# Two of the four expert-row scatters of each round moved behind the residual sum

**Profiler page.** The page is one execution under the profiler, slowest core; times in us unless marked ns, Lnnn a source line. Parts: engine busy times, 40 slices in busy tenths (PEclk is TensorE's granted clock), DMA queues, the critical chain, the costliest instruction groups (busy, mean ns, idle before and its releaser), DMA issues.

```text
span 733.3 us, 14448 instructions
## 1 busy us (share of the span) xinstructions
PE 586.1 (80%) x3889; PEld 447.2 (61%) x3889; DVE 527.9 (72%) x1557; ACT 487.0 (66%) x904; POOL 493.5 (67%) x571
## 2 busy tenths in 40 slices
PE   2589999788798887996885799769999999999300
PEld 1357666666566665664653577558888888888200
DVE  6267889888788698787884467737777777777364
ACT  3337887777668575775565787658888888888100
POOL 4624546878868778685788557756778788887800
PEclk9969999999989899898998599989999999999755
DMA  4998998797977889777825456998777787877089
GB/s 109 106 125 131 151 144 148 117 135 144 161 134 103 143 139 144 119 108 120 138 76 149 142 177 200 226 263 239 246 229 242 238 244 247 241 235 223 24 356 330
DMA packets 107569, 127.31 MB, mean 174 GB/s; under 512 B 19949, under 2 KB 86009, under 8 KB 106496
## 3 DMA queue, kind: packets, MB, share of 16 engines
q1 hardware_dynamic: 89600, 105.34, 67.8%
q0 software_dynamic: 9088, 16.94, 7.6%
q10 hardware_dynamic: 8832, 4.46, 2.1%
HBM read 69.26 MB, written 33.72 MB: 140 GB/s over the span
## 4 chain that ended last, share of the span: by engine, by line
PE 39%; POOL 13%; DMA 12%; issue 9%; DVE 5%; ACT 5%; SPq 2%; ACTq 1%; POOLq 0%; DVEq 0%
POOL slots L583 7%; DMA slots<-y_row,slot_idx 5%; PE ps_max L939 4%; PE ps_max L940 4%; PE ps_max L941 4%; DMA probs<-comb 3%; DMA probs<-slots 3%; PE ps_st L824 3%; PE ps_av L842 2%; PE ps_max L812 2%; PE ps_proj L992 2%; PE ps_route L984 2%; PE ps_st L939 2%; PE ps_st L940 2%; PE ps_st L941 2%
## 5 line engine op out<-in xcount | busy, mean ns | idle before, releaser
L1023 DVE TENSOR_REDUCE row_max<-ps_max 128x2 f32<-128x512 f32 x256 | 173.6, 685 | 74.1 <-PE ps_max L812 69.6
L648 POOL DMA_INDIRECT comb<-probs,gate_row x156 | 178.4, 1143 | 42.9 <-issue 38.9
L673 ACT ACTIVATE probs<-ps_st 128x512 f32<-128x512 f32 x256 | 146.4, 593 | 69.0 <-PE ps_st L824 67.2
L1248 DVE TENSOR_TENSOR k_stack<-probs,k_stack 128x512 fp32r<-128x512 f32 x156 | 108.1, 693 | 75.7 <-ACT k_stack L774 73.7
L812 PE MATMUL ps_max<-k_stack,q_stack 96*128 96x256 f32 x512 | 134.2, 348 | 32.0 <-DVE row_max L1023 18.5
L583 POOL DMA_INDIRECT slots<-y_row,slot_idx x128 | 125.3, 979 | 40.6 <-issue 40.1
L812 PEld LDWEIGHTS ps_max<-k_stack,q_stack 96*128 96x128 f32 x512 | 84.6, 204 | 79.0 <-DVE row_max L1023 41.0
L824 PE MATMUL ps_st<-q_stack,k_stack 128*128 128x256 f32 x512 | 110.5, 300 | 24.3 <-ACT probs L673 22.4
L824 PEld LDWEIGHTS ps_st<-q_stack,k_stack 128*128 128x128 f32 x512 | 82.8, 200 | 32.3 <-ACT probs L673 28.4
L842 PE MATMUL ps_av<-probs,v_aug 128*32 128x256 f32 x1024 | 71.3, 398 | 0.0
L771 ACT ACTIVATE probs<-ps_st,b_cur 128x512 f32<-128x512 f32 x78 | 53.8, 690 | 23.1 <-DMA b_cur<-b_all 16.3
(11 more groups left out here) (175 smaller groups left out, 1283.9 us busy)
## 6 DMA issues: line engine op xcount, KB each, us to landing
q_stack<-w_split SPq DMA_DIRECT2D x78, 512.0 KB, 4.7
probs<-slots SPq DMA_DIRECT2D x39, 260.0 KB, 4.9
q_stack<-q_hi SPq DMA_DIRECT2D x64, 128.0 KB, 4.5
k_stack<-k_hi SPq DMA_DIRECT2D x64, 128.0 KB, 4.7
probs<-comb SPq DMA_DIRECT2D x8, 1024.0 KB, 7.9
X<-in_L_attn_x_dram SPq DMA_DIRECT2D x16, 256.0 KB, 7.2
q_stack<-q_lo SPq DMA_DIRECT2D x32, 128.0 KB, 4.6
k_stack<-k_lo SPq DMA_DIRECT2D x32, 128.0 KB, 6.0
```

Source lines behind the costliest of these rows:

```text
L648: pool.indirect_dma_start(comb_rows, bass.IndirectOffsetOnAxis(gate_row[r][:, c, 1:2].bitcast(I32), 0), res[r][:, c * P:(c + 1) * P], None ...
L673: act.activation(probs[slot % 2][:, h, :, :], ps_st[h % 2][:], ACT.Exp, scale=DK ** -0.5).then_inc(exp_done, 1)
L1023: dve.tensor_reduce(row_max[slot % 2][:, sc, 2 * hp:2 * hp + 2], ps_max[k % 2][:], AX.X, ALU.max).then_inc(smax_reduced, 1)
L1248: dve.tensor_tensor(lo, x, hi.bitcast(F32), ALU.subtract).then_inc(s, 1)
```

**Starting point.**

| | before |
|---|---|
| runs, median (lowest to highest) | 731.64 us (730.05 to 733.32) |
| the profiled execution's own time | 735.11 us |
| its span in the profile | 733.3 us |
| TensorE (PE) busy | 586.1 us, 80% |
| VectorE (DVE) busy | 527.9 us, 72% |
| ScalarE (ACT) busy | 487.0 us, 66% |
| GpSimd (POOL) busy | 493.5 us, 67% |
| scatters of rows to slots, line 583 | 128, mean 979 ns, 125.3 us busy |
| share of them in the chain that ended last | POOL 7%, DMA 5% |

**Computes.**

```python
x = x + attention(layernorm(x), Wq, bq, Wk, bk, Wv, bv, gamma, beta)
u = layernorm(x).reshape(n, 128)
gates = sigmoid(u @ centroids.T)               # n x 8, the best 2 kept and normalized
h = gelu(einsum('nd,edf->enf', u, W1) + b1)    # 8 experts, 512 wide
outs = einsum('enf,efd->end', h, W2) + b2
x = x + einsum('ne,end->nd', gates, outs)
```

**Change tried.** The loop over four chunks becomes a helper. Chunks 0 and 1 are scattered where all four were, chunks 2 and 3 behind the residual sum and, in an odd round, behind q_lo. All waits stay.

```diff
+            def scatter_rows(par, k, chunks):
+
+                for c in chunks:
+                    pool.indirect_dma_start(slots, bass.IndirectOffsetOnAxis(slot_idx[par][:, k, c:c + 1], 0),
+                                            y_row[par][k][:, c, :], None).then_inc(scattered[par][k], 16)
+
@@
                     wait(pool, ticked, 2 * n + k)
                     pool.tensor_tensor(tick[1][:], tick[0][:], tick[0][:], ALU.add).then_inc(ticked, 1)
-                    for c in range(4):
-                        pool.indirect_dma_start(slots, bass.IndirectOffsetOnAxis(slot_idx[par_s][:, k, c:c + 1], 0),
-                                                y_row[par_s][k][:, c, :], None).then_inc(scattered[par_s][k], 16)
+                    scatter_rows(par_s, k, (0, 1))
@@
                 if t.odd and t.pair(3):
                     n, par = t.pair(3)
                     lo_part(n, par, q_f32, q_hi, q_lo, q_hi_ready, q_lo_ready)
+                if pr:
+                    scatter_rows(pr[1], k, (2, 3))
                 if ln2:
```

**Outcome.** Run time went up by 6.3%.

The changed kernel is slower. Its median is 781.51 us (770.78 to 784.37, 10 runs) against 733.57 us (730.05 to 737.85, 10 runs) for the kernel before; the ratio is 1.0626, with a 95% interval of 1.0579 to 1.0673. That is 48 us more by the medians, and outside the predicted range. The ratio and its interval are taken over the fast executions alone, the medians over all ten.

The account below looks back on a forecast made before the run. It took the ring through GpSimd's last odd-round scatter and ScalarE's y_row write as the bound. Six rings gave 16 us, all 14 at most 37 us; it took 20 us more, so 752 us, range 734 to 770.

Parts of the forecast that it names:

- the right side: Whole kernel: slower by over 0.5%, chance 0.75; within 0.5% 0.12, faster by over 0.5% 0.13.
- The bottleneck: Attention stage: GpSimd's last odd-round scatter must land before ScalarE overwrites y_row; its delay passes straight through to ScalarE.
- a ring: Attention stage: GpSimd's scatter, its landing, ScalarE's y_row write, matmuls and the next round's av_done wait on one another.
- One such wait in four rounds, six in all: Odd rounds of the attention stage: about six rings in 14 pairs, 6 x 2.64 = 16 us lost.
- the case in which all rounds bind: Attention stage: the odd rounds between bind as well, 14 x 2.64 = 37 us lost at most.
- The last scatter 2.6 to 3.4 us later: GpSimd's odd rounds: att_n, sum and q_lo run first, 2.64 us, plus about 0.8 us idle for rden where on time.
- A landing shorter by some tenths: Odd rounds: two scatters leaving earlier may shorten the last scatter's landing by some tenths of a us.
- Even rounds cost little: GpSimd's even rounds: moving two k = 1 scatters costs little, as their rows are needed a round later.
- The residual earlier, so that the second layer norm is eased: GpSimd's residual sum: comes 2.5 us earlier and eases the second layer norm; if that sets the ring, 726 us.

**Why the prediction had the right side and too small a size.**

**The main cause.** The two scatters that moved in the odd rounds carry the k = 0 rows (those of each token's first expert), which ScalarE must see landed before it may overwrite their buffer y_row at the start of the next round. They now leave almost 4 us later, ScalarE stands still for them in nearly every period of two rounds (twelve of thirteen), and TensorE and then GpSimd stand still behind it. With the split in the odd rounds alone the kernel took 775.7 us, with the split in the even rounds alone 723.5 us, against 732.4 us for the kernel before on the same chip. With the whole split in place, but the late scatters read from a copy of their own so that ScalarE need not wait for them, it took 730.6 us, although ScalarE then had one more copy to make, and the ratio to the kernel before was 0.9993 (0.9947 to 1.0038).

**The bottleneck: right.** The prediction saw a ring: GpSimd's last scatter of an odd round, its landing, ScalarE's write of y_row, the matmuls of the next round, and their end (av_done), for which GpSimd waits. ScalarE's idle time before y_row that the scatters ended went from 28.7 us in nine waits to 68.2 us in twelve.

**One such wait in four rounds, six in all: this step failed.** The prediction read from two waits 47.45 us apart that only every second odd round was bound, took six, and got 16 us. That did not even fit the kernel before, in which scatters had ended nine such waits. In the changed kernel a scatter released twelve of the thirteen writes of y_row, and over the twelve periods between them the stage grew by 35.2 us in the profile, 2.9 us each. In the kernel before, the other four writes had been released by the shift of the layer norm, with 1.6 to 2.1 us of idle time before it; a scatter that leaves almost 4 us later uses up what slack they had. The prediction named the case in which all rounds bind, as 14 times 2.64 = 37 us at most, and did not take it.

**The last scatter 2.6 to 3.4 us later: too small.** It was 3.7 to 4.0 us: 8.21 us behind the tick, the small operation that opens GpSimd's scatters of the round, instead of 4.18 to 4.51. The terms are seen in one round of the changed kernel: 1.05 us idle for rden, then 0.62, 0.73 and 1.26 us for att_n, the sum and q_lo, and 0.35 us in two gaps, 4.0 us in all. Here rden is the reciprocal of the softmax denominator, which VectorE makes. The idle time for it, which the prediction left out of its sum, is there in most rounds (23.7 us in 23 waits). With q_lo alone put behind the two scatters, so that they left 1.2 us sooner, the kernel took 763.3 us: 31 us more than the kernel before on the same chip, instead of the 48 us of the whole change.

**A landing shorter by some tenths: too small as well.** The five last k = 0 scatters whose landing each trace has took 6.5 us in the mean (5.8 to 7.6) instead of 7.5 us (6.0 to 8.5). This took back about 1 us of the 4.

**The clock: not in the sum at all.** TensorE idles behind ScalarE's wait, for 4.0 to 4.4 us in most periods; the granted clock then falls from 1.00 to 0.50, and two ps_st matmuls take 0.80 us instead of 0.40. With added matmuls in this hole, and ScalarE's wait unchanged at 70.8 us, the kernel took 766.6 us against 780.2 us for the changed one on the same chip, so the loss fell from 47.4 to 33.9 us. How much of the loss is clock is not shown by this, since the kernel before loses clock too: in this stage the granted clock was 0.94 before, 0.86 in the changed kernel and 0.97 with the added matmuls. TensorE's busy time in the stage, for nearly the same number of matmuls (1905 and 1894 in the trace), went from 223.4 to 237.7 us, so by an estimate from these two the slower matmuls added at most some 14 us there. That the loss went past the 37 us that the prediction called the most fits this term and the larger delay; no run parts the two.

**Even rounds cost little: right, but not for the reason given.** The prediction said that the k = 1 rows (each token's second expert) are needed a round later. They are overwritten a round later than the k = 0 rows, but they are scattered a round later as well. What sets them apart is the place in the next round: ScalarE's round has eight steps, h = 0 to 7, one for each head; it overwrites the k = 0 rows from step h = 1 on and the k = 1 rows in step h = 6. In the round of the changed kernel shown here, the copy that overwrites the k = 1 rows came 8.9 us behind the start of their last scatter, and ScalarE stood idle before none of these copies between 120 and 460 us (start us, us, what):

```profile
246.90 0.96 POOL L567 DMA_INDIRECT slots<-y_row,slot_idx  x1 [0.30 <-issue]
...
255.76 0.64 ACT L764 ACTIVATE y_row<-y_row 128x512 f32<-128x512 f32 x1
```

By itself the even split gained 8.9 us. On top of the odd split nothing of this is left: the ratios are 1.0577 (1.0511 to 1.0644) with the odd split alone and 1.0626 (1.0579 to 1.0673) with both, and their intervals overlap. GpSimd then waits 20.5 us for k_hi, an input of k_lo, as against 2.1 us with the odd split alone, and two scatters stand behind that wait.

**The residual earlier, so that the second layer norm is eased: not seen.** Where the shift of that layer norm released ScalarE's write, ScalarE had stood idle 1.6 to 2.1 us in the kernel before, and the same 1.6 to 2.1 us with the even rounds alone split.

**What stays open.** Why the last k = 0 scatter lands in 4.1 to 4.4 us when only the even rounds are split, and in 6.0 to 8.5 us in the kernel before, was not isolated. One difference that the traces show: SyncE's six copies into q_stack and k_stack, which wait for k_lo, go out earlier with the even rounds split, since k_lo then stands behind two scatters and not four. The last of them started 6.3 us ahead of the last k = 0 scatter (225.22 and 231.50 us) and not 3.8 us (280.24 and 284.01 us). That this is what shortens the landing was not tested. Nor was it tried how the loss divides between more waits, longer ones and the clock.

**What to carry to other kernels.**

Before an asynchronous store is moved behind other work, ask who overwrites its source and how soon. Here the same move changed the time by -9 us for the scatters whose source is overwritten late in the next round and by +43 us for those whose source is overwritten at its start. A wait that binds in some periods is no bound on the loss, because the others may have little slack: count how many can bind once the store is later, not how many do now. And where a wait leaves TensorE without work, as here for 4 us in each period, look at the granted clock behind it; filling the hole gave back 13.5 us.

**What the runs showed of the hardware.**

A scatter of the same size, 128 rows of 520 bytes, landed in anything from 2.3 to 8.5 us. In the kernel with the odd split alone, two in a row at 321.6 and 323.0 us landed in 2.3 to 2.4 us, while the DMA engines' share was only 0.24 (321 to 327 us):

```profile
DMA to landing us min/median/max: 2.3/2.3/2.4
```

The Trainium skill, "DMA: Bandwidth & Descriptors", section "Anatomy of one DMA — SWDGE (gpsimd) path", fits such a transfer with 2.0 us plus its bytes at 436 GB/s; for 66,560 bytes that is an estimate of 2.15 us. The trace agrees where the queues are quiet, and not in the rounds that count, where the last k = 0 scatter took 5.8 to 7.6 us in the changed kernel and 6.0 to 8.5 us in the kernel before. The share of the DMA engines alone does not tell the time: with it at 1.04 such a scatter landed in 4.3 us, in the kernel with only the even rounds split, and with it at 1.12 in 8.2 us, in the kernel before.

TensorE's clock fell behind shorter idle times too, and came back late. In the kernel before, a wait of ScalarE left TensorE idle for 2.6 us until 293.98 us, and 0.75 us more followed ahead of 296.36 us. The clock then stood at 0.50 from 296 to 302 us, though TensorE was busy all the time from 298 us on. In the changed kernel, behind 4.2 us of idle time, it was at 0.50 from 295 to 297 us and at 0.89 in the two us behind that. The rows of the kernel before (first TensorE's timeline, then windows: us, then busy time and count of PE, PEld, DVE, ACT and POOL, the granted clock, the DMA share, GB/s):

```profile
293.98 0.50 PE L824 MATMUL ps_st<-q_stack,k_stack 128*128 128x256 f32 x2 [2.61 <-ACT probs L673]
...
296.36 0.80 PE L824 MATMUL ps_st<-q_stack,k_stack 128*128 128x256 f32 x2 [0.75 <-ACT probs L673]
```

```profile
294.00:296.00 2.00, 1.61 (x12) 1.40 (x12) 0.35 (x1) 2.00 (x5) 1.46 (x2) 0.89 1.04 157
296.00:298.00 2.00, 1.64 (x7) 1.64 (x8) 2.00 (x4) 1.38 (x3) 1.91 (x2) 0.50 0.33 109
298.00:300.00 2.00, 2.00 (x13) 1.62 (x15) 2.00 (x4) 1.44 (x3) 1.92 (x4) 0.50 0.00 0
300.00:302.00 2.00, 2.00 (x18) 0.88 (x11) 0.95 (x4) 0.35 (x1) 0.95 (x1) 0.50 0.36 93
```
